# The router's matmuls of a two-layer block kernel with operands exchanged: gate weights stationary, tokens streaming, result turned back

## The chip, the cores and the metric

One core of one Trainium2 chip. The metric is device microseconds for one execution of the whole program. Engines: TensorE (PE, with its weight loads as PEld), VectorE (DVE), ScalarE (ACT), GpSimd (POOL) and SyncE (SP), which here issues DMAs. Each engine executes its own list of instructions in order, and semaphores tie the lists together.

## The reference

Eight sequences of 1024 tokens of 256 values go through two layers. Each layer normalises the tokens and adds an attention and a feed-forward part to them. The first layer's feed-forward part is a mixture of eight experts, of which each token takes one, and the logits that choose it are what the change is about:

```python
xn = _layernorm(x)
x = x + _L0_attn_ref(xn, ...) + _L0_ffn_ref(xn, ...)

def _L0_ffn_ref(x, router_w, router_b, expert_w, expert_b):
    xt = x.reshape(b * s, h)                       # h = 256
    logits = xt @ router_w + router_b              # 8 experts
    probs = jax.nn.softmax(logits, axis=-1)
    gate = jnp.max(probs, axis=-1)
    idx = jnp.argmax(probs, axis=-1)
    out_all = jnp.einsum('th,ehd->ted', xt, expert_w) + expert_b[None, :, :]
    e_out = jnp.take_along_axis(out_all, idx[:, None, None], axis=1)[:, 0, :]
    y = gate[:, None] * e_out
```

The second layer has a hyperbolic attention with a learned metric (`met1`, `met2`) and a dense feed-forward part (`ffn1`, `gelu`, `ffn2`). Everything is float32 at the interface.

## The kernel before

**Blocks and periods.** The work is 16 blocks (`BLOCKS`, L45), one for each layer and sequence: 0 and 1 are first-layer blocks, then a second-layer block and a first-layer block take turns, and 14 and 15 are of the second layer. A block's attention has 16 heads in four groups, and a group is a period: 64 periods. In a period TensorE computes the scores of its group (`score`, L896), ScalarE their exponentials (L1101), TensorE the product with the values (`product`, L914: four heads in four column strips of 32, 17 columns of weights each). At the same time the row maxima of the next period are computed (`max`, L924, reduced on VectorE at L1236); at the end they are joined, turned (`max_turn`, L995) and sent by SyncE's DMA (L829) into rows of `qstack`, for which the first score of the next period waits. The queries and keys of two periods ahead (`qk`, L982) are written in the same way into the stacks by 12 DMAs (L822, L824).

**Fills.** All else is put between these: for the next block the normalisation, its transposes (`ln_turn`, L934, four to a bank of 512 columns, copied by ScalarE into `srcT`), and for a first-layer block the router and the expert tiles. `srcT` holds the tokens with the 256 values on the partitions, in two chunks (`KC` = 2) of 128.

**The router.** `router_stages` (L125) is the chain router, route_a, route_b, route_c, rank, rank_a, rank_b, scatter. The router's matmuls (L951 to L954) take 128 tokens of one chunk as stationary weights and stream the gate's eight columns: eight token tiles of two chunks, and 64 columns of one bank as the result, a token to a partition. VectorE adds the bias (L1364) into `logit`. route_a takes the maximum (L1370) and the difference, ScalarE the exponential (L1148); route_b and route_c make the one-hot rows; rank is two matmuls on TensorE (L959, L960) that count tokens of each expert; rank_a and rank_b turn the counts into places on VectorE (to L1445); scatter is eight indirect DMAs on GpSimd (L1685). SyncE's first tile_in (L855 to L862) waits for the scatter's landing, and then loads the tile's expert weights and tokens; what comes later in SyncE's list waits behind it.

**The order.** No order is written out by hand. `stages` (L525) gives nine streams of stages with due times (`spread`), and `Desk` (L401) merges them into one list: it keeps a clock for each engine, made of `PE_COST` (L213) and `AFTER` (L217), puts a TensorE stage when what it `needs` (L260) is done and its due time is the earliest, and puts stages of other engines as soon as they are ready. Three PSUM banks at a time can hold fills (`HOLD`, L58), of seven. Every engine's program walks this one list and picks its own parts. `needs` has no clause for scatter; for rank it names route_c, for tile_in the scatter. The router costs 1.9 on TensorE and 0.25 on VectorE in these tables.

Of the kernel before, what the change touches and what calls it, by code (L numbers as in the profile page):

```python
# [17 lines left out]
P = 128  # L18
# [4 lines left out]
TT = T // P  # L23
KC = D // P
NE = 8
# [5 lines left out]
HALF = 512  # L31
# [54 lines left out]
def max_diagonal(n, t, half):  # L86
# [7 lines left out]

FILLS = ("ln_turn", "hy_turn", "values", "router", "qk", "heads", "max_turn", "o_turn",
         "o_proj", "rank", "tile_turn", "expert", "met1", "met2", "ffn1", "ffn2", "fold", "fold_bias", "up_turn")
# [28 lines left out]
def router_stages(bi):  # L125
    return [(kind, (bi,)) for kind in ("router", "route_a", "route_b", "route_c", "rank", "rank_a", "rank_b", "scatter")]

# [77 lines left out]
def width_of(kind, args):  # L205
    if kind == "score":
        return (HALF - first_col(*args[:3])) / HALF
    if kind == "product":
# [4 lines left out]
PE_COST = {"ln_turn": 0.46, "hy_turn": 0.46, "heads": 0.46, "rank": 0.12, "tile_turn": 0.23, "o_turn": 0.46, "up_turn": 0.46,  # L213
           "max_turn": 0.12, "fold": 0.9, "fold_bias": 0.7, "router": 1.9, "values": 0.9, "qk": 0.9, "expert": 0.9, "met1": 0.9,
           "met2": 0.9, "ffn1": 0.9, "ffn2": 0.9, "o_proj": 0.9}
# [4 lines left out]
    "fold": [("act", 0.6)], "fold_bias": [("dve", 0.2)], "high": [("act", 1.6), ("dve", 1.9)], "high_bias": [("dve", 1.5)],  # L220
    "router": [("dve", 0.25)], "expert": [("dve", 0.45)], "met1": [("act", 0.69)], "met2": [("act", 0.69), ("dve", 0.5)],
    "ffn1": [("dve", 0.7)], "ffn2": [("dve", 0.7)],
# [37 lines left out]
def needs(kind, args):  # L260

    a = args[0] if args else 0
    if kind == "score" and args[1:] == (0, 0, 0):
        return [("max_turn", (a,))]
    if kind == "product":
        n, hq, kt = args
# [16 lines left out]
    if kind == "qk":  # L283
        bi, quad = divmod(a, NQ)
# [22 lines left out]
    if kind == "router":  # L307
        return [("ln_turn", (a, 3))] + ([("qk_rest", (0, 1))] if a == 0 else [])
    if kind == "route_c":
        return [("route_b", args)] + ([("combine", (earlier_l0(a, 2), 3))] if earlier_l0(a, 2) is not None else [])  # L310
# [3 lines left out]
    if kind == "tile_in":  # L314
        bi, j = args
# [4 lines left out]
    if kind == "expert":  # L320
        bi, j = args
# [4 lines left out]
    if kind == "gather":  # L326
        bi, t = args
# [39 lines left out]
    if kind in ALONE:  # L367
# [5 lines left out]
ALONE = {"ln_rstd": "ln_var", "ln_bias": "ln_rstd", "hy_clip": "ln_turn", "hy_square": "hy_clip", "hy_b": "hy_a",  # L373
         "hy_c": "hy_b", "hy_d": "hy_c", "route_a": "router", "route_b": "route_a", "o_x0": "o_proj",
         "ln_var": "ln_stats", "rank_a": "rank", "rank_b": "rank_a", "high_bias": "fold_bias"}
# [205 lines left out]
def signals(kind, args):  # L581
# [28 lines left out]
    "hy_scale": [("dve_log", 1)], "hy_turn": [("pe_fill", 1), ("act_fill", 1)],  # L610
    "router": [("pe_fill", 1), ("dve_fill", 1)], "rank": [("pe_fill", 1), ("dve_rank", 1), ("dve_fill", 1)],
    "rank_a": [("dve_rank", 5)], "rank_b": [("dve_rank", 12)], "scatter": [], "gather": [], "tile_in": [],
# [263 lines left out]
def tensor_program(pe, c, o):  # L876
    s = c.sem
# [3 lines left out]
    for at, (kind, args, i, pieces) in enumerate(o.stages):  # L881
        last = i == pieces - 1
        if (kind, args) in o.bank:
            bank = c.bank[o.bank[kind, args]]
# [4 lines left out]
        if kind == "score":  # L889
            n, hq, kt, j = args  # L890
            slot, c0 = n % SLOTS, first_col(n, hq, kt)
            if (hq, kt, j) == (0, 0, 0):
                pe.wait_ge(s[f"max_in{slot}"], 48 * (n // SLOTS + 1))
                if n == 0:
# [3 lines left out]
                      start=True, stop=True).then_inc(s["pe_scores"], 1)  # L898
        elif kind == "product":
            n, hq, kt = args  # L900
            bi, quad = divmod(n, NQ)
# [11 lines left out]
            for j in range(QH):  # L913
                m = pe.matmul(c.pv[32 * j:32 * j + VC, c0:HALF], c.values[bi % 2][:, kt, QH * quad + j, :],  # L914
                              c.prob[o.rank["score", (n, hq, kt, 3)] // QH % 2][:, j, c0:HALF],
                              start=(kt == 0), stop=(kt == key_tiles(n, hq) - 1))
            m.then_inc(s["pe_product"], 1)
        elif kind == "max":
            n, j, t, half = args
# [9 lines left out]
        elif kind in ("ln_turn", "hy_turn"):  # L929
            bi, t2 = args  # L930
# [6 lines left out]
        elif kind == "values":  # L937
            bi, t2 = args
# [9 lines left out]
        elif kind == "router":  # L948
            bi, = args
            pe.wait_ge(s["act_fill"], o.after("act_fill", "ln_turn", bi, 3))  # L950
            for t in range(TT):  # L951
                for k in range(KC):
                    m = pe.matmul(bank[:, t * NE:(t + 1) * NE], c.srcT[bi % 2][:, k, t * P:(t + 1) * P], c.rw[:, k, :],
                                  start=(k == 0), stop=(k == KC - 1))  # L954
            m.then_inc(s["pe_fill"], 1)
# [125 lines left out]
def scalar_program(act, c, o):  # L1081
    s = c.sem
# [7 lines left out]
    for at, (kind, args, i, pieces) in enumerate(o.stages):  # L1090
# [58 lines left out]
        elif kind == "hy_c":  # L1149
            act.wait_ge(s["dve_hy"], o.before("dve_hy", 4, "hy_c", *args) + 1)  # L1150
            act.activation(c.small[:, 8, :], c.small[:, 6, :], ACT.Ln).then_inc(s["act_ln"], 1)
        elif kind == "o_turn":
            act.wait_ge(s["pe_fill"], o.after("pe_fill", "o_turn", *args))
# [65 lines left out]
def vector_program(dve, c, o):  # L1219
# [7 lines left out]
    for at, (kind, args, i, pieces) in enumerate(o.stages):  # L1227
# [122 lines left out]
        elif kind == "values" and layer_of(args[0]) == 0:  # L1350
# [5 lines left out]
                              ALU.add).then_inc(s["dve_fill"], 1)  # L1356
        elif kind == "router":
            bi, = args
            dve.wait_ge(s["pe_fill"], o.after("pe_fill", "router", bi))
            if bi == 0:  # L1360
                dve.wait_ge(s["pool_const"], POOL_CONSTS)
                dve.wait_ge(s["weights_first"], 16 * FIRST_WEIGHTS)
                dve.wait_ge(s["act_warm"], 1)
            dve.tensor_tensor(c.logit[:], bank[:, 0:TT * NE].rearrange("p (t n) -> p t n", t=TT),  # L1364
                              c.rb[:].rearrange("p (o n) -> p o n", o=1).to_broadcast((P, TT, NE)),
                              ALU.add).then_inc(s["dve_fill"], 1)
        elif kind == "route_a":
            had = o.before("dve_route", 2, "route_a", *args)
            dve.wait_ge(s["dve_fill"], o.after("dve_fill", "router", *args))
            dve.tensor_reduce(c.lmax[:], c.logit[:], AX, ALU.max).then_inc(s["dve_route"], 1)  # L1370
# [435 lines left out]
```

## Time and profile before

| | |
|---|---|
| median of three runs | 4186.89 us |
| lowest, highest | 4177.78, 4190.60 us |
| the profiled execution | 4192.43 us |
| its span | 4190.5 us |
| TensorE busy | 3928.0 us (94%) |
| VectorE, ScalarE, GpSimd busy | 2891.0, 2368.9, 762.4 us |
| mean granted clock of TensorE | 0.968 |

The profile is of one execution. A row of the timeline names start, duration, engine, line and operation, then output and inputs, and in brackets the idle time before it and what ended it. Matmuls overlap, so what a group of them takes is read from the start of its first to the start of the next group, and not from their durations. The granted clock is a share of 2.4 GHz; 0.50 is 1.2 GHz.

### The profile page before, as it was taken

Reading aid. Unit: us, or ns where it says so; the run is one execution under the profiler, and the core shown is the slowest. Engines: PE = TensorE matmul, PEld = TensorE weight load, DVE = VectorE, ACT = ScalarE, POOL = GpSimd, SP = SyncE. Lnnn points to the kernel's source line nnn. Section 1 sums busy time; section 2 is a strip of 40 time slices with the busy share of each in tenths; the row PEclk is TensorE's granted clock in tenths of the full one; section 3 lists DMA queues with packets and bytes.
Section 4 is the critical chain, followed back from the end, with each engine's and each line's share of the span. In section 5 each row is a group of like instructions: output and inputs, shape, how many; then the busy total and the mean of one; then the engine's idle time right before and its main releaser. Section 6 shows DMA issues by size and latency. Waiting matters only on the chain.

```text
span 4190.5 us, 60136 instructions
## 1 busy us (share of the span) xinstructions
PE 3928.0 (94%) x21728; PEld 1881.6 (45%) x21728; DVE 2891.0 (69%) x6182; ACT 2368.9 (57%) x4441; POOL 762.4 (18%) x832
## 2 busy tenths in 40 slices
PE   6898999899999899998999989999899999999997
PEld 3444544345444454344544445434454444544442
DVE  5776487575776767766777658776587665776773
ACT  2564466454566546565565655656456564566665
POOL 2312211222110221102211022111321112111100
PEclk7998999999999999999999999999999999999999
DMA  6444231342332432333332432324232442211210
GB/s 177 81 76 92 54 63 33 73 90 56 60 46 65 84 47 38 52 72 78 43 51 44 79 70 36 51 58 81 57 43 41 78 85 50 34 34 21 34 19 11
DMA packets 159191, 247.00 MB, mean 59 GB/s; under 512 B 32176, under 2 KB 83632, under 8 KB 157616
## 3 DMA queue, kind: packets, MB, share of 16 engines
q1 hardware_dynamic: 152272, 225.60, 29.4%
q0 software_dynamic: 6144, 16.79, 1.4%
q8 instruction: 173, 2.83, 0.3%
q10 hardware_dynamic: 480, 0.79, 0.1%
q14 instruction: 122, 1.00, 0.1%
HBM read 96.01 MB, written 44.83 MB: 34 GB/s over the span
## 4 chain that ended last, share of the span: by engine, by line
PE 76%; issue 5%; ACT 5%; DMA 5%; DVE 4%; SPq 3%; POOL 2%; POOLq 0%; DVEq 0%; ACTq 0%
PE pv L914 17%; PE bank L896 15%; PE bank L924 13%; PE bank L1045 5%; PE bank L1035 5%; PE bank L982 4%; PE bank L1027 3%; PE bank L1011 2%; PE bank L1019 2%; PE bank L971 2%; ACT prob L1101 2%; DVE maxes L1236 2%; PE bank L944 1%; SPq L822 1%; PE bank L990 1%
## 5 line engine op out<-in xcount | busy, mean ns | idle before, releaser
L1101 ACT ACTIVATE prob<-bank 128x512 f32<-128x512 f32 (+3 forms) x3584 | 1851.6, 552 | 1334.3 <-PE bank L896 1319.9
L1236 DVE TENSOR_REDUCE maxes<-bank 128x1 f32<-128x512 f32 (+3 forms) x3584 | 2030.6, 624 | 503.4 <-PE bank L924 360.3
L896 PE MATMUL bank<-qstack,kstack 99*128 99x512 bf16 (+3 forms) x3584 | 1181.5, 364 | 70.4 <-DMA qstack<-mpart 35.2
L924 PE MATMUL bank<-kstack,qstack 96*128 96x512 bf16 (+3 forms) x3584 | 1046.7, 363 | 41.7 <-DVE maxes L1236 21.8
L914 PE MATMUL pv<-prob,values 128*17 128x512 f32 (+3 forms) x7168 | 880.8, 564 | 39.5 <-POOL prob L1645 19.0
L896 PEld LDWEIGHTS bank<-qstack,kstack 99*128 99x128 bf16 x3584 | 322.7, 98 | 909.3 <-ACT prob L1101 334.6
L924 PEld LDWEIGHTS bank<-kstack,qstack 96*128 96x128 bf16 x3584 | 346.0, 99 | 421.6 <-DVE maxes L1236 82.4
L1645 POOL TENSOR_SCALAR_AFFINE_SELECT prob<-prob 128x512 f32<-128x512 f32 x256 | 168.8, 660 | 811.0 <-ACT prob L1101 810.8
L914 PEld LDWEIGHTS pv<-prob,values 128*17 128x17 f32 x7168 | 119.3, 95 | 358.7 <-issue 180.6
L1045 PE MATMUL bank<-wcon,hid 128*128 128x256 f32 x1024 | 264.5, 386 | 4.5 <-ACT hid L1172 3.4
L1035 PE MATMUL bank<-normT,wexp 128*128 128x256 f32 x1024 | 264.9, 382 | 1.7 <-ACT prob L1101 1.5
L1659 POOL TENSOR_SCALAR part<-rest 128x512 bf16<-128x512 f32 x128 | 79.9, 624 | 918.8 <-DVE rest L1481 912.9
L927 PE MATMUL bank<-causal,ident_bf 128*128 128x128 bf16 x1024 | 222.1, 225 | 0.0
L1045 PEld LDWEIGHTS bank<-wcon,hid 128*128 128x128 f32 x1024 | 194.9, 193 | 52.2 <-issue 5.0
L1655 POOL TENSOR_TENSOR rest<-rest,part 128x512 f32<-128x512 f32 x64 | 76.7, 1199 | 753.7 <-DVE part L1488 753.7
L1035 PEld LDWEIGHTS bank<-normT,wexp 128*128 128x128 f32 x1024 | 189.1, 190 | 47.6 <-ACT prob L1101 7.4
L1661 POOL TENSOR_TENSOR part<-rest,part 128x512 bf16<-128x512 f32 x128 | 148.1, 1157 | 10.7
L982 PE MATMUL bank<-srcT,w0qk 128*128 128x512 f32 x256 | 140.4, 638 | 1.1 <-ACT srcT L1117 1.1
L971 PE MATMUL bank<-w_tile,xT_tile 128*128 128x256 f32 x480 | 131.2, 397 | 0.5 <-ACT prob L1101 0.5
L927 PEld LDWEIGHTS bank<-causal,ident_bf 128*128 128x128 bf16 x1024 | 102.5, 100 | 64.8 <-issue 4.6
L982 PE MATMUL bank<-srcT,w1qk 128*128 128x512 f32 x256 | 129.7, 599 | 0.4 <-DVE maxes L1236 0.2
L1019 PE MATMUL bank<-normT,wm 128*128 128x512 f32 x256 | 119.7, 596 | 0.0
(181 smaller groups left out, 3192.0 us busy)
## 6 DMA issues: line engine op xcount, KB each, us to landing
qstack<-part SPq DMA_DIRECT2D x384, 128.0 KB, 6.2
kstack<-part SPq DMA_DIRECT2D x378, 128.0 KB, 6.5
w_tile<-in_expert_w SPq DMA_DIRECT2D x120, 384.0 KB, 3.1
x_tile<-sorted_x SPq DMA_DIRECT2D x120, 128.0 KB, 3.2
sorted_y<-y_tile SPq DMA_DIRECT2D x120, 128.0 KB, 1.7
acc<-in_x SPq DMA_DIRECT2D x8, 1024.0 KB, 5.4
x_scratch<-acc SPq DMA_DIRECT2D x32, 256.0 KB, 2.1
acc<-x_scratch SPq DMA_DIRECT2D x8, 1024.0 KB, 4.8
```

The costliest lines, as they stand in the source:

```text
L896: pe.matmul(bank[:, c0:HALF], c.kstack[slot][0:SROWS + MROWS, j, kt * P:(kt + 1) * P], c.qstack[slot][0:SROWS + MROWS, j, hq * HALF + c0:( ...
L914: m = pe.matmul(c.pv[32 * j:32 * j + VC, c0:HALF], c.values[bi % 2][:, kt, QH * quad + j, :], c.prob[o.rank["score", (n, hq, kt, 3)] // QH ...
L924: m = pe.matmul(bank[:, 0:width], c.qstack[slot][0:SROWS, j, t * P:(t + 1) * P], c.kstack[slot][0:SROWS, j, half * HALF:half * HALF + widt ...
L927: m = pe.matmul(bank[:, width - P:width], c.ident_bf[:], c.causal[:], start=False, stop=True)
L971: m = pe.matmul(bank[:, 0:D], c.xT_tile[:, k, :], c.w_tile[:, k, :], start=(k == 0), stop=(k == KC - 1))
L982: m = pe.matmul(bank[:], c.wqk[L][:, i, quad, :], c.srcT[bi % 2][:, i, half * HALF:(half + 1) * HALF], start=(i == 0), stop=last)
L1019: m = pe.matmul(bank[:], c.wm1[:, i, mt * P:(mt + 1) * P], c.normT[:, i, half * HALF:(half + 1) * HALF], start=(i == 0), stop=last)
L1035: m = pe.matmul(bank[:, i * QUARTER:(i + 1) * QUARTER], c.wexp[:, k, (2 * hp + i) * P:(2 * hp + i + 1) * P], c.normT[:, k, q * QUARTER:(q ...
L1045: m = pe.matmul(bank[:, half * D:(half + 1) * D], c.ffn_hidden()[:, ht, half * P:(half + 1) * P], c.wcon[:, ht, :], start=(ht == 0), stop= ...
L1101: act.activation(c.prob[step_ % 2][:, j, c0:HALF], bank[:, c0:HALF], ACT.Exp, scale=SCALE).then_inc(s["act_exp"], 1)
L1236: dve.tensor_reduce(c.maxes[n % 2][:, half, j, t:t + 1], bank[:, 0:width], AX, ALU.max, negate=True).then_inc(s["dve_max"], 1)
L1645: pool.affine_select(out=view, in_=view, compare_op=ALU.is_ge, fill=0.0, base=0, pattern=[[0, QH], [1, P]], channel_multiplier=-1).then_in ...
```

## The change

The gate's eight columns become the stationary weights, and the tokens stream: four matmuls (two chunks, two halves of 512 tokens), with the halves in two column strips of one bank, partitions 0 to 7 and 32 to 39. ScalarE copies the two strips into `turned`, and two new stages, `router_turn` 0 and 1, turn four tiles of 128 tokens each back, into a bank of their own; VectorE adds the bias for one half at a time. `turned` is also the buffer of the attention's output (`o_turn`, L1154). The tables get costs for the new stages, and route_a waits for the second turn.

```diff
-    return [(kind, (bi,)) for kind in ("router", "route_a", "route_b", "route_c", "rank", "rank_a", "rank_b", "scatter")]
+    first = [("router", (bi,)), ("router_turn", (bi, 0)), ("router_turn", (bi, 1))]
+    return first + [(kind, (bi,)) for kind in ("route_a", "route_b", "route_c", "rank", "rank_a", "rank_b", "scatter")]
...
-           "max_turn": 0.12, "fold": 0.9, "fold_bias": 0.7, "router": 1.9, "values": 0.9, "qk": 0.9, "expert": 0.9, "met1": 0.9,
+           "max_turn": 0.12, "fold": 0.9, "fold_bias": 0.7, "router": 0.9, "router_turn": 0.4, "values": 0.9, "qk": 0.9, "expert": 0.9, "met1": 0.9,
...
-    "router": [("dve", 0.25)], "expert": [("dve", 0.45)], "met1": [("act", 0.69)], "met2": [("act", 0.69), ("dve", 0.5)],
+    "router": [("act", 1.2)], "router_turn": [("dve", 0.25)], "expert": [("dve", 0.45)], "met1": [("act", 0.69)], "met2": [("act", 0.69), ("dve", 0.5)],
...
+    if kind == "router_turn":
+        return [("router", args[:1])] + ([("router_turn", (a, 0))] if args[1] else [])
+    if kind == "route_a":
+        return [("router_turn", (a, 1))]
...
             pe.wait_ge(s["act_fill"], o.after("act_fill", "ln_turn", bi, 3))
-            for t in range(TT):
-                for k in range(KC):
-                    m = pe.matmul(bank[:, t * NE:(t + 1) * NE], c.srcT[bi % 2][:, k, t * P:(t + 1) * P], c.rw[:, k, :],
-                                  start=(k == 0), stop=(k == KC - 1))
+            for k in range(KC):
+                for half in range(2):
+                    m = pe.matmul(bank[32 * half:32 * half + NE, :], c.rw[:, k, :],
+                                  c.srcT[bi % 2][:, k, half * HALF:(half + 1) * HALF], start=(k == 0), stop=(k == KC - 1))
+            m.then_inc(s["pe_fill"], 1)
+        elif kind == "router_turn":
+            bi, half = args
+            pe.wait_ge(s["act_fill"], o.after("act_fill", "router", bi))
+            rows = slice(32 * half, 32 * half + NE)
+            for t in range(4):
+                m = pe.transpose(bank[:, t * NE:(t + 1) * NE], c.turned[rows, t * P:(t + 1) * P], c.ident[rows, rows])
             m.then_inc(s["pe_fill"], 1)
...
+        elif kind == "router":
+            act.wait_ge(s["pe_fill"], o.after("pe_fill", "router", *args))
+            act.copy(c.turned[0:NE, :], bank[0:NE, :])
+            act.copy(c.turned[32:32 + NE, :], bank[32:32 + NE, :]).then_inc(s["act_fill"], 1)
...
-            dve.tensor_tensor(c.logit[:], bank[:, 0:TT * NE].rearrange("p (t n) -> p t n", t=TT),
-                              c.rb[:].rearrange("p (o n) -> p o n", o=1).to_broadcast((P, TT, NE)),
+            dve.tensor_tensor(c.logit[:, 4 * half:4 * half + 4, :], bank[:, 0:4 * NE].rearrange("p (t n) -> p t n", t=4),
+                              c.rb[:].rearrange("p (o n) -> p o n", o=1).to_broadcast((P, 4, NE)),
                               ALU.add).then_inc(s["dve_fill"], 1)
```

## Rows read from the trace of the kernel before

**Rows 1.** Page, part 4: shares of the chain that ended last.

```profile
PE 76%; issue 5%; ACT 5%; DMA 5%; DVE 4%; SPq 3%; POOL 2%; POOLq 0%; DVEq 0%; ACTq 0%
```

**Rows 2.** The router's line: duration ns min/median/max, first and last start us.

```profile
L953 PE MATMUL bank<-rw,srcT x256: 171/256/361, 23.4 to 3229.4; 128*128 128x8 f32 x128
```

**Rows 3.** Stretches: from:to, us, busy of PE, PEld, DVE, ACT, POOL; clock; DMA.

```profile
162.10:165.50 3.40, 3.40 (x13) 1.25 (x14) 2.70 (x6) 0.50 (x3) 0.63 (x1) 0.50 0.09 27
2720.93:2724.42 3.49, 3.49 (x34) 3.49 (x33) 0.95 (x2) 0.69 (x1) 0.00 (x0) 1.00 0.00 0
2725.50:2728.90 3.40, 3.40 (x14) 0.59 (x12) 2.12 (x6) 1.04 (x3) 1.82 (x2) 0.50 0.00 0
3219.00:3225.00 6.00, 6.00 (x36) 2.97 (x35) 3.71 (x6) 4.79 (x10) 0.00 (x0) 1.00 0.00 0
3230.70:3234.10 3.40, 3.40 (x13) 0.59 (x12) 2.16 (x7) 1.14 (x3) 1.76 (x2) 0.50 0.00 0
```

**Rows 4.** The chain that ended last, 2685 to 2766 us: start us, us, what.

```profile
2721.09 3.47 PE bank L953 x32
...
2734.40 0.03 PE bank L959
...
2743.43 0.18 DVE tile_ex L1445
...
2754.67 2.40 DMA sorted_x<-tok,place
...
2758.77 0.56 SPq L829
...
2760.01 2.22 DMA qstack<-mpart
...
2762.36 1.01 PE bank L896 x2
```

**Rows 5.** Stretches of block 10, columns as in rows 3.

```profile
2720.93:2743.61 22.68, 22.65 (x128) 10.21 (x126) 17.16 (x54) 11.49 (x21) 1.82 (x2) 0.92 0.00 1
2756.00:2762.40 6.40, 0.05 (x2) 0.07 (x2) 2.81 (x5) 0.00 (x0) 1.46 (x2) 0.79 0.40 122
```

**Rows 6.** Timeline: scores after the gaps, first and last of four.

```profile
1750.90 0.58 PE L896 MATMUL bank<-qstack,kstack 99*128 99x512 bf16 x1 [7.79 <-DMA qstack<-mpart]
...
3267.40 1.01 PE L896 MATMUL bank<-qstack,kstack 99*128 99x512 bf16 x2 [6.32 <-DMA qstack<-mpart]
```

**Rows 7.** Timeline of TensorE, 3219 to 3224 us: transposes, and a product.

```profile
3219.05 1.47 PE L934 MATMUL bank<-ident,tok 128*128 128x128 f32 x12
3220.36 0.38 PE L896 MATMUL bank<-qstack,kstack 99*128 99x512 bf16 x1
...
3222.84 1.05 PE L914 MATMUL pv<-prob,values 128*17 128x512 f32 x8
3223.82 0.39 PE L896 MATMUL bank<-qstack,kstack 99*128 99x512 bf16 x1
```

**Rows 8.** ScalarE's copy of a bank; timeline of VectorE's addition and max reductions.

```profile
L1154 ACT COPY turned<-bank x64: 575/585/598, 315.7 to 4179.4; 128x512 f32<-128x512 f32 x64
...
2724.60 0.23 DVE L1364 TENSOR_TENSOR logit<-bank,rb 128x64 f32<-128x64 f32 x1 [2.72 <-PE bank L953]
...
2744.12 1.88 DVE L1236 TENSOR_REDUCE maxes<-bank 128x1 f32<-128x512 f32 x3
```

**Rows 9.** Timeline: ends of the second periods of blocks 0 and 4.

```profile
206.42 0.84 PE L914 MATMUL pv<-prob,values 128*17 128x384 f32 x4 [6.22 <-POOL prob L1645]
...
1225.58 1.83 SPq L829 DMA_DIRECT2D qstack<-mpart  x3
...
1230.69 0.60 PE L896 MATMUL bank<-qstack,kstack 99*128 99x512 bf16 x2
```

**Rows 10.** First-layer block's first score to the next's; columns as in rows 3.

```profile
1358.10:1875.80 517.70, 489.32 (x2724) 233.72 (x2722) 361.91 (x768) 292.20 (x549) 94.43 (x99) 0.97 0.31 57
2382.10:2886.70 504.60, 481.88 (x2711) 231.23 (x2709) 357.71 (x763) 291.89 (x548) 95.57 (x99) 0.98 0.32 58
```

More of the change, by code:

```diff
@@ L87, in max_diagonal @@
     return layer(n) == 0 and half == t // 4
-FILLS = ("ln_turn", "hy_turn", "values", "router", "qk", "heads", "max_turn", "o_turn",
+FILLS = ("ln_turn", "hy_turn", "values", "router", "router_turn", "qk", "heads", "max_turn", "o_turn",
          "o_proj", "rank", "tile_turn", "expert", "met1", "met2", "ffn1", "ffn2", "fold", "fold_bias", "up_turn")
@@ L373 @@
 ALONE = {"ln_rstd": "ln_var", "ln_bias": "ln_rstd", "hy_clip": "ln_turn", "hy_square": "hy_clip", "hy_b": "hy_a",
-         "hy_c": "hy_b", "hy_d": "hy_c", "route_a": "router", "route_b": "route_a", "o_x0": "o_proj",
+         "hy_c": "hy_b", "hy_d": "hy_c", "route_b": "route_a", "o_x0": "o_proj",
          "ln_var": "ln_stats", "rank_a": "rank", "rank_b": "rank_a", "high_bias": "fold_bias"}
@@ L610 @@
     "hy_scale": [("dve_log", 1)], "hy_turn": [("pe_fill", 1), ("act_fill", 1)],
-    "router": [("pe_fill", 1), ("dve_fill", 1)], "rank": [("pe_fill", 1), ("dve_rank", 1), ("dve_fill", 1)],
+    "router": [("pe_fill", 1), ("act_fill", 1)], "router_turn": [("pe_fill", 1), ("dve_fill", 1)], "rank": [("pe_fill", 1), ("dve_rank", 1), ("dve_fill", 1)],
     "rank_a": [("dve_rank", 5)], "rank_b": [("dve_rank", 12)], "scatter": [], "gather": [], "tile_in": [],
@@ L1356, in vector_program @@
                               ALU.add).then_inc(s["dve_fill"], 1)
[L1357 to L1360, printed above, removed]
+        elif kind == "router_turn":
+            bi, half = args
+            dve.wait_ge(s["pe_fill"], o.after("pe_fill", "router_turn", bi, half))
+            if (bi, half) == (0, 0):
                 dve.wait_ge(s["pool_const"], POOL_CONSTS)
@@ L1368, in vector_program @@
             had = o.before("dve_route", 2, "route_a", *args)
-            dve.wait_ge(s["dve_fill"], o.after("dve_fill", "router", *args))
+            dve.wait_ge(s["dve_fill"], o.after("dve_fill", "router_turn", *args, 1))
             dve.tensor_reduce(c.lmax[:], c.logit[:], AX, ALU.max).then_inc(s["dve_route"], 1)
```

## The prediction

> **What bounds the kernel now.** I read the page's chain first. TensorE makes up 76% of the chain that ended last [rows 1], so a microsecond taken from TensorE should count, unless the stage it is taken from ends on something else. So the second thing to read is the stage, not the average. The router (L953) runs eight times, once for each first-layer block: 256 recorded matmuls, 32 a time [rows 2]. One of them, in the period that starts at 2685 us, occupies TensorE from 2720.93 to 2724.42: 3.49 us for matmuls of eight columns each, at the full clock [rows 3].
>
> Third, what comes behind it. After the router the granted clock falls to 0.50 for 3.40 us. It does so after seven of the eight routers, for 3.4 us, once for 6.8; the eighth stands in the start-up, where the clock is low much of the time. First, last and the one followed here are shown [rows 3]. 3.40 us at 1.2 instead of 2.4 GHz is work for 1.70 us, so a router costs TensorE about 3.49 + 1.70 = 5.2 us.
>
> Fourth, what ends that period. The chain goes from the router over the rank matmul (L959), the end of the ranking on VectorE (L1445), eight indirect DMAs on GpSimd (scatter, L1685), their landing at 2757.07, and then SyncE's queue: the first tile_in waits for that landing, and queued behind it is the DMA of the row maxima (L829), for which the first score of the next period waits [rows 4]. TensorE stands from 2756.0 to 2762.4: 0.05 us busy in 6.40 [rows 5]. The same wait, released by the same DMA, ends four periods (blocks 6, 8, 10, 12), 7.79 us the first time, 6.32 the last [rows 6]. (Blocks are numbered by the one that is being attended.) In these four what counts is the **latency from the router to the scatter**, and not how much TensorE has to do.
>
> **The change, part by part.** *The router's matmuls.* Removed: 16 matmuls in 32 passes, 3.49 us. Added: four of 512 columns with eight columns of weights, two halves of the tokens going to two column strips of the array. No row shows exactly that. The nearest is the product (L914): four such matmuls in four strips (8 passes) hold TensorE from 3222.84 to 3223.82, 0.98 us, of which two passes of 512 columns in series are 0.86 (0.43 each, as one pass of a strip starts 0.43 us after the other; estimate) and 0.12 is what surrounds them [rows 7]. Two halves side by side and two chunks of the contraction in series: 2 x 0.86 + 0.12 = 1.85 us. If the strips did not run side by side, 4 x 0.86 = 3.4. I take 1.85, since the product does run side by side.
>
> *The turns.* Added: two groups of four transposes. Twelve transposes hold TensorE from 3219.05 to 3220.36, 0.109 us each [rows 7]; four are 0.44, with a start 0.5. Low end: 0.1 for a group, since only eight columns stream; high end: 0.9, if each goes in two passes. I take 0.5, two groups 1.0. The Trainium skill (TensorEngine Tiling (Array Packing), Key Properties) says that a change of tiling mode drains the array, which speaks against this change, as it adds three such places; the 0.12 us around the product, which is such a change each time, is all that the trace leaves for it, and at that price the three are under 0.4 us a router.
>
> *TensorE's account for one router:* 1.85 + 1.0 - 3.49 = -0.6 us (bounds -1.4 and +1.7), and the half-clock stretch. The new matmuls are of the form of qk's (L982), which stand in stretches at clock 1.00, as that from 3219 to 3225 us [rows 3]; so I expect the low stretch behind the router to go: -1.7 (bound 0). Together -2.3 us.
>
> *ScalarE.* Added: two copies of 512 columns. The same operation from a whole bank takes 0.585 us [rows 8]; that it has eight partitions and not 128 I take to change nothing, so 1.17. ScalarE is busy 11.5 of 22.7 us there [rows 5]; its queue has exponentials behind the copies, for whose banks the scores wait, and that is covered as long as TensorE has fills. Without the cover it costs up to 1.2.
>
> *VectorE.* One addition of 0.23 us becomes two [rows 8]: +0.22. Each new wait on this queue (for the two turns) holds up the max reductions behind it, and these free the banks of the max matmuls.
>
> *The chain.* Before, the router's last matmul released the logits. Now: matmuls 1.85, copies 1.17, turn 0.5, addition 0.23, turn 0.5, addition 0.23, and some 0.3 us for each of four hand-overs (estimate): 5.7 us at least against 3.7 (3.49 and 0.23), and at each hand-over a place in an in-order queue; a product ahead on TensorE (0.98), or max reductions ahead on VectorE (three in 1.88 [rows 8]) can be waited for each time. So the one-hot is ready 2 to 6 us later in terms of other work done. What hides that: VectorE. From the router's start to the end of the ranking it is busy 17.16 of 22.68 us [rows 5], with the max reductions between the steps. The planner will put more of those ahead of the ranking. Three of them (1.88 us) stand behind its end now [rows 8]. If all three go ahead: 17.16 + 0.22 + 1.88 = 19.3 of work. Idle time was 5.52; 1.64 of it goes with the shorter router, about 1.0 with the half-clock stretch (VectorE idles 1.28 of its 3.40 [rows 3]), and some 0.5 comes back at the turns: 3.4. Sum 22.7, as before. So in the four periods that end on this chain I forecast **0** each, between -3 (nothing moves ahead and the 2.3 and more counts) and +4 (the latency of 6 is hidden only by 2). The 2.3 us that TensorE saves there go into the gap of [rows 5].
>
> Will the maxima's DMA get ahead of tile_in? Then the 6 us of gap would go. I think not: `needs` has no clause for scatter, so the planner takes it as ready at once, and puts tile_in close behind the ranking, while max_turn comes a dozen of scores later. That order is not near a turning point.
>
> *The other routers.* In block 4 the maxima's DMA is issued from 1225.58 for 1.83 us, lands some 1.9 later (estimate, after the 2.22 of [rows 4], which has a hand-over in it), at 1229.3, and the score follows at 1230.69 without a gap [rows 9]; some 1 us can be gained before the DMA binds: -1. The router of block 1 stands upstream of a product that waits 6.22 us for a mask queued behind the scatter on GpSimd [rows 9]; its ranking is far behind the router, on TensorE's work, so I give it -2. The one at 767 us is TensorE's own: -2. The start-up: 0. Sum: 4 x 0 - 1 - 2 - 2 = **-5 us**.
>
> *The order of all else.* The planner's costs for the router change, so the order behind it does. How much that can move is seen where blocks hold the same work: a second-layer block and the first-layer block before it take 517.7 us in one place and 504.6 in another [rows 10]. The later ones repeat, and I take them to fall back into the same pattern; +-8 us for this.
>
> The profiled execution took 4192.4 us (span 4190.5); the median of the runs is 4186.9, 5.5 below. -5 gives 4187.4 for a profile, and 4182 for the median.
>
> **The rivals.** *Faster:* the ranking keeps its place among the max reductions, and the chain gets shorter by TensorE's 2.3 us in all seven periods: -16 us, 4171. For it: a chain that runs through TensorE from the router to the rank matmul, 2721 to 2734 [rows 4]. Against it: the two turns, which the planner cannot place before their copies.
>
> *Slower:* the added latency takes the place of the saving. Place: the router-to-scatter chain of the four periods. Price: 6 us of hand-overs less some 1 that stays of TensorE's saving, 5 x 4 = 20 and the other blocks 0: 4207. It decides from the point at which the max reductions run out before the ranking, so that VectorE stands idle for the turns.
>
> *The strips do not overlap:* TensorE +1.0 instead of -0.6, the chain +1.6 longer in four periods, the clock still better: about +5, 4192.
>
> *The clock stays low:* the turns stand a few microseconds behind the router, and behind them or between them the clock falls as it does now. The 1.70 us are lost as before; in the four periods this lengthens the chain by some 0.7 (VectorE's 1.0 of idle time less what it makes up), in the other three it costs about as much: -5 + 7 x 0.7 = 0, 4187. Against it: twelve transposes in a row, 1.3 us, stand in a stretch at clock 1.00 [rows 3, 7]. The Trainium skill (TensorE: Matmul & The Clock Gate, Part 4: PE-mode transpose) says that the full clock does not engage for transposes; by it the stretch with twelve of them should not have been at 1.00, and the trace disagrees.
>
> *Another pattern:* two of the later pairs fall back to 512 to 518 us: +15 to +25, 4205.
>
> **How the numbers follow.** Forecast 0.38; strips 0.06 and clock 0.07, both within the bound too; faster 0.26; slower 0.14; another pattern 0.09. About 0.3% (12.6 us) is what a measurement of this kernel can tell from no change; so faster 0.26, same 0.51, slower 0.23. Range: from -5 with -3 x 4 and -8, that is -25, to -5 with +4 x 4 and +12: 4161 to 4210.
>
> **What would show it.** Right: the router's matmuls hold TensorE for 1.8 to 2.0 us, two passes starting together; the granted clock stays at 1.00 behind them; the copies take 0.58 each; the gap before the first score in blocks 6 to 12 is 7 to 10 us, still released by the DMA of the maxima, and the router-to-score distance is 41 us or so, as now (2721 to 2762). Wrong: a gap that is gone, which means that SyncE's order has changed; a distance over 45; a pair span that differs from 505 by more than 5.

## The result, and the profile after

The changed kernel takes **4155.99 us** (median; 4152.80 to 4157.53), beside 4187.81 for the kernel before in the same comparison: a ratio of 0.9928, 95% interval 0.9912 to 0.9943. That is 32 us, below the range of the prediction. The profiled execution has a span of 4155.8 us, 34.7 less than before, and a mean granted clock of 0.976 (0.968).

First the router itself, in the second period of block 8 (the timeline; columns as in rows 7; TensorE, then ScalarE's copies and VectorE's additions). Before, a router took 3.49 us on TensorE (block 10, [rows 3]).

```profile
2182.44 1.89 PE L958 MATMUL bank<-srcT,rw 128*8 128x512 f32 x8
2184.26 0.60 PE L901 MATMUL bank<-qstack,kstack 99*128 99x512 bf16 x2
...
2187.85 0.41 PE L966 MATMUL bank<-ident,turned 8*128 8x8 f32 x4
2188.19 0.39 PE L901 MATMUL bank<-qstack,kstack 99*128 99x512 bf16 x1
...
2190.47 0.41 PE L966 MATMUL bank<-ident,turned 8*128 8x8 f32 x4
2190.81 0.39 PE L929 MATMUL bank<-kstack,qstack 96*128 96x512 bf16 x1
...
2184.37 0.57 ACT L1167 COPY turned<-bank 8x512 f32<-8x512 f32 x1 [1.14 <-PE bank L958]
2184.96 0.58 ACT L1168 COPY turned<-bank 8x512 f32<-8x512 f32 x1
...
2189.10 0.18 DVE L1381 TENSOR_TENSOR logit<-bank,rb 128x32 f32<-128x32 f32 x1
...
2190.91 0.19 DVE L1381 TENSOR_TENSOR logit<-bank,rb 128x32 f32<-128x32 f32 x1 [0.43 <-PE bank L966]
```

The router holds TensorE for 1.82 us (2182.44 to 2184.26), each turn for 0.34. The logits are whole at 2191.10, 8.7 us behind the router's start; before it was 3.9 (2720.93 to 2724.83, [rows 3, 8]). The clock behind three of the routers (stretches; columns as in rows 3):

```profile
1680.70:1688.00 7.30, 7.30 (x46) 2.37 (x45) 5.89 (x12) 5.19 (x9) 1.77 (x2) 1.00 0.00 0
2182.40:2195.00 12.60, 12.60 (x72) 4.38 (x72) 10.00 (x21) 7.73 (x14) 1.77 (x2) 1.00 0.00 1
3198.00:3212.00 14.00, 14.00 (x76) 4.89 (x76) 11.35 (x24) 8.11 (x15) 1.77 (x2) 1.00 0.00 0
```

It stays at 1.00 behind all seven routers outside the start-up; before it fell behind all seven [rows 3].

Now the end of that period: SyncE's queue and TensorE at the first score of the next period (the timeline).

```profile
2211.21 1.82 SPq L834 DMA_DIRECT2D qstack<-mpart  x3
...
2231.34 0.36 SPq L865 DMA_DIRECT2D w_tile<-in_expert_w  x1
...
2216.47 1.03 PE L1047 MATMUL bank<-normT,wexp 128*128 128x256 f32 x4
2217.33 0.60 PE L901 MATMUL bank<-qstack,kstack 99*128 99x512 bf16 x2
```

Set it beside [rows 4, 6]. Before, SyncE issued tile_in first and the maxima's DMA behind it, and TensorE stood for 6 to 8 us. Now **the maxima's DMA (L834) is issued 20 us ahead of tile_in (L865)**, and the score follows its neighbour without a gap, 34.9 us behind the router (before 41.4). The same order stands in the second periods of blocks 4, 6, 8 and 12. In block 10 tile_in is still ahead, but the router starts 13.9 us into the period and not 35.6, so the order costs nothing there: TensorE idles 1.04 us in that period instead of 7.38.

Where the time went, by stretches (up to the first score; blocks 0 and 1; 2 to 5; 6 to 13; 14), first of before, then of after. Columns as in rows 3.

```profile
0.00:93.33 93.33, 55.34 (x203) 31.04 (x204) 47.16 (x137) 18.22 (x16) 24.56 (x58) 0.73 0.73 190
93.33:561.77 468.44, 423.87 (x2482) 214.82 (x2481) 320.57 (x757) 250.79 (x542) 110.69 (x126) 0.94 0.38 76
561.77:1603.87 1042.10, 986.62 (x5458) 474.27 (x5457) 727.20 (x1541) 585.49 (x1098) 195.87 (x207) 0.97 0.32 59
1603.87:3635.62 2031.75, 1935.57 (x10847) 929.33 (x10846) 1432.51 (x3047) 1167.82 (x2188) 381.99 (x397) 0.98 0.32 58
```

```profile
0.00:98.33 98.33, 53.32 (x194) 28.17 (x195) 50.46 (x143) 20.06 (x19) 28.11 (x62) 0.77 0.69 180
98.33:562.88 464.55, 416.73 (x2448) 206.78 (x2449) 319.00 (x755) 252.15 (x544) 107.20 (x122) 0.94 0.39 77
562.88:1576.57 1013.69, 968.68 (x5434) 464.20 (x5433) 721.61 (x1538) 585.98 (x1101) 196.26 (x206) 0.99 0.32 61
1576.57:3600.16 2023.59, 1937.50 (x10795) 918.09 (x10796) 1438.78 (x3055) 1168.88 (x2196) 378.63 (x396) 0.98 0.32 58
```

This is not where I looked for it. The blocks 6 to 13, with the four gaps, give 8 us: their second-layer blocks gain 30 (271.9, 270.9, 269.9, 269.9 us become 260.4, 262.8, 266.3, 262.9), and the first-layer blocks between lose 22 (7, 9 and 11: 6.0, 7.1 and 9.4 longer). Blocks 2 to 5 give 28, of which 18 are TensorE's busy time (clock 0.97 to 0.99) and 10.5 its idle time. These are single executions: where two kernels below have the same list, such stretches differ by 8.2 us (from the start to block 4, before and experiment 3: 1093.3 and 1085.1) and by 3.2 us (blocks 6 to 13, before and experiment 7), so a few us in one of them are no finding. Among the idle time is a wait in block 2 that I had not looked at (waits of TensorE, 692 to 847 us in before, then 691 to 835 in after: how long, times, longest):

```profile
PE bank L896 <- DMA qstack<-mpart: 7.9, 1, 7.9
PE bank L924 <- DMA kstack<-part: 3.4, 1, 3.4
```

```profile
PE bank L929 <- DVE maxes L1253: 2.5, 2, 2.2
...
```

Two things changed at once, then: the operations, and the list in which the planner hands all stages to the queues. The experiments pull them apart.

### The profile page after: what moved, and what is told of

The parts are those of the page before. It is cut to its first block, busy times and chain, and to the rows that moved or that the text cites. A ratio compares the mean times of both kernels' runs of the same rounds, so it can differ in the third digit from the quotient of the medians.

```text
span 4155.8 us, 59910 instructions
## 1 busy us (share of the span) xinstructions
PE 3902.4 (94%) x21600; PEld 1847.8 (44%) x21600; DVE 2892.3 (70%) x6190; ACT 2373.6 (57%) x4457; POOL 759.5 (18%) x832
## 4 chain that ended last, share of the span: by engine, by line
PE 76%; DMA 5%; DVE 5%; ACT 5%; issue 3%; SPq 3%; POOL 2%; POOLq 0%; DVEq 0%; ACTq 0%
PE pv L919 17%; PE bank L901 16%; PE bank L929 13%; PE bank L1057 5%; PE bank L1047 5%; PE bank L994 4%; PE bank L1039 3%; PE bank L1031 3%; PE bank L1023 3%; ACT prob L1113 2%; PE bank L983 2%; DVE maxes L1253 2%; PE bank L949 2%; SPq L827 1%; DMA out<-acc 1%
## 5 line engine op out<-in xcount | busy, mean ns | idle before, releaser
L1559 DVE TENSOR_TENSOR hid<-bank,bexp 128x512 f32<-128x512 f32 x128 | 87.5, 684 | 46.5 <-PE bank L1047 46.4
```

## The experiments

**1. The new list with the old operations.** From the changed kernel: its list with the turns struck out; matmuls, addition and semaphores of the router as before.

```diff
-        self.stages, self.bank, self.bank_before = desk.order, desk.bank, desk.bank_before
+        self.stages = [x for x in desk.order if x[0] != "router_turn"]
...
-            for k in range(KC):
-                for half in range(2):
-                    m = pe.matmul(bank[32 * half:32 * half + NE, :], c.rw[:, k, :],
-                                  c.srcT[bi % 2][:, k, half * HALF:(half + 1) * HALF], start=(k == 0), stop=(k == KC - 1))
...
+            for t in range(TT):
+                for k in range(KC):
+                    m = pe.matmul(bank[:, t * NE:(t + 1) * NE], c.srcT[bi % 2][:, k, t * P:(t + 1) * P], c.rw[:, k, :],
+                                  start=(k == 0), stop=(k == KC - 1))
```

> The changed kernel's list of stages, with the two turns struck out of it, and the router computed as in the kernel before (32 passes of eight columns, one addition on VectorE at the router's place, no copies on ScalarE). Theory A (SyncE's order): in the new list the maxima's DMA stands ahead of the first tile_in, so the 6 us gaps are gone although the router is the old one; about 4170, between the two kernels. Theory B (TensorE's time): the router's 1.6 us and the low clock behind it are back, and with them the whole gain: 4185 to 4190. Theory C (the list elsewhere fell better, in blocks 2 to 5): blocks 2 to 5 keep their 28 us, 4160 to 4165. In all three the granted clock is low again behind the routers.

Measured: 4173.66 us beside 4191.41, ratio 0.9962 (0.9947 to 0.9976). Of the gain of 0.72%, 0.38% comes with a list alone, with not one instruction changed. The time is nearest to theory A's 4170; B falls, and of C so much stands that blocks 2 to 5 keep most of their 28 us. The gaps are gone (idle time of block 6's second period 1.7 us, before 9.8), blocks 2 to 5 take 1020.4 us. One thing was unexpected: the old router's matmuls do not always bring the clock down (stretches behind the routers of blocks 4 and 6):

```profile
1193.10:1196.50 3.40, 3.40 (x14) 1.44 (x17) 2.58 (x6) 1.08 (x2) 1.77 (x2) 0.51 0.00 0
1692.90:1704.00 11.10, 11.10 (x75) 6.32 (x74) 8.21 (x16) 5.14 (x9) 1.77 (x2) 1.00 0.01 2
```

It falls in four of seven places here.

**2. The old list with the new operations.** From the kernel before: the four matmuls, ScalarE's copies and the eight small turns; both turns stand ahead of route_a in the list, in the router's own bank, with one addition of 64 columns.

```diff
+        for x in desk.order:
+            first = desk.bank_before.get(x[:2]) if x[2] == 0 else None
+            for turn in [("router_turn", y[1], 0, 1) for y in (first, x) if y and y[0] == ("router" if y is first else "route_a")]:
+                if turn not in self.stages[-40:]:
+                    self.stages.append(turn)
+            self.stages.append(x)
```

> The list of stages of the kernel before, with the new router: streaming tokens, two copies, both turns close ahead of route_a into the router's own bank (one behind the other, ordered by a semaphore), one addition of 64 columns. Theory A: SyncE's order is the old one, so the gaps of 6 us before the first scores of four periods stay, and the shorter router only moves the chain: 0 to -2 us in each, 4180 to 4186. Theory B: TensorE's 1.6 us and the 1.7 of the low clock are saved at seven routers, less the turns: 4168 to 4172. Theory C: blocks 2 to 5 as before, 4180 to 4186. In all three no low clock behind the routers.

Measured: 4178.32 beside 4191.41, ratio 0.9969 (0.9957 to 0.9982): between theory A's numbers and B's, with A's gaps in place. The place of block 10 (timeline of TensorE and SyncE):

```profile
2708.13 1.89 PE L962 MATMUL bank<-srcT,rw 128*8 128x512 f32 x8
...
2711.28 0.88 PE L974 MATMUL bank<-ident,turned 8*128 8x8 f32 x8 [0.51 <-ACT turned L1175]
...
2747.80 1.01 PE L905 MATMUL bank<-qstack,kstack 99*128 99x512 bf16 x2 [6.28 <-DMA qstack<-mpart]
...
2743.39 0.36 SPq L869 DMA_DIRECT2D w_tile<-in_expert_w  x1
...
2744.28 1.83 SPq L838 DMA_DIRECT2D qstack<-mpart  x3
```

The order of SyncE and the gap are those of before [rows 4, 6]. The ranking ends 21.0 us behind the router (22.7), the next score comes at 39.7 (41.4), and the four periods are 1.5 to 2.6 us shorter. So the operations **shorten** the chain if their place in the list is close behind the router. The clock falls behind no router. Experiments 1 and 2 together make 0.9962 x 0.9969 = 0.9931, beside 0.9928 for the change, so the list and the operations add up.

**3. The order of one queue.** From the kernel before: SyncE's first tile_in of blocks 5, 7, 9, 11 and 13 is moved behind the next maxima's DMA; nothing else.

```diff
+def moved(order):
+    out = list(order)
+    for bi in L0_BLOCKS[3:]:
+        i = out.index(("tile_in", (bi, 0), 0, 1))
+        x = out.pop(i)
+        j = next(k for k in range(i, len(out)) if out[k][0] == "max_turn")
+        out.insert(j + 1, x)
+    return out
```

> The kernel before; only in SyncE's list the first tile_in of blocks 5, 7, 9, 11 and 13 is moved behind the next DMA of the maxima. Router, clock and every other engine's list as before. Theory A: the 6.3 to 7.8 us gaps go, 4 x 6 = 24 to 27 us, if nothing later takes them back: 4162 to 4168. Theory B and theory C: no change, 4184 to 4190.

Measured: 4170.54 beside 4191.41, ratio 0.9960 (0.9948 to 0.9971), a little above theory A's 4162 to 4168; B and C fall. Block 10 (timeline of SyncE and TensorE):

```profile
2734.53 1.81 SPq L839 DMA_DIRECT2D qstack<-mpart  x3
2739.68 0.36 SPq L870 DMA_DIRECT2D w_tile<-in_expert_w  x1
...
2737.76 0.89 PE L906 MATMUL bank<-qstack,kstack 99*128 99x512 bf16 x2
```

The score has no gap before it and comes 35.1 us behind the router. Each of the four periods is 6.0 to 6.4 us shorter, and the period behind it gives 2.1 to 4.3 of that back in new idle time: of 24.8 us in the four, 11.6 are left. That is most of a gain of 17 us (0.40%), for five moved stages.

**4. The same order taken back in the changed kernel.** tile_in of blocks 5, 7, 9, 11 and 13 directly behind scatter (11 stands there already).

```diff
+        x = ("tile_in", (bi, 0), 0, 1)
+        out.remove(x)
+        out.insert(out.index(("scatter", (bi,), 0, 1)) + 1, x)
```

> The changed kernel; only in SyncE's list the first tile_in of blocks 5, 7, 9 and 13 is moved back to directly behind the scatter, so ahead of the maxima's DMA. Theory A: the first score of four periods waits for the scatter's landing again, which comes 44 us behind the router where the maxima's DMA now goes out after 30: about 10 to 12 us more in each, 4195 to 4205. Theory B and theory C: 4154 to 4158.

Measured: 4203.67 beside 4191.41, ratio 1.0032 (1.0020 to 1.0045), within theory A's numbers; some 44 us more than the changed kernel by the two ratios. Block 8 (timeline):

```profile
2248.36 0.43 SPq L876 DMA_DIRECT2D x_tile<-sorted_x  x1
2248.83 1.83 SPq L843 DMA_DIRECT2D qstack<-mpart  x3
...
2252.35 1.01 PE L910 MATMUL bank<-qstack,kstack 99*128 99x512 bf16 x2 [10.13 <-DMA qstack<-mpart]
```

The gap is back, and larger: 10.13 us. The score comes 45.2 us behind the router (before 41.4), and the second periods of blocks 4, 6, 8 and 12 are 11.6, 11.9, 10.3 and 10.2 us longer than in the changed kernel. With this list and SyncE's old order the change is **slower** than the kernel before.

**5 and 6. The planner told that scatter needs the ranking.** The missing clause on which the prediction leaned, in the changed kernel and in the kernel before:

```diff
+    if kind == "scatter":
+        return [("rank_b", args)]
```

> The changed kernel with one clause more in the planner's needs: scatter waits for rank_b. Operations as in the changed kernel; only the merged list differs. Theory A (SyncE's order is most of it): the maxima's DMA ahead of the first tile_in in all five periods now (in the changed kernel in four), and GpSimd's list knows when the scatter can start: -2 to -8 us against the changed kernel, 4150 to 4158. Theory C (the list elsewhere decides): anything within 15 us of the changed kernel, either way.

Measured in the changed kernel: 4170.21 beside 4191.29, ratio 0.9949 (0.9932 to 0.9965). Theory A's 2 to 8 us of gain did not come; by the ratios it is 9 us slower than without the clause (0.9928), but the two intervals overlap. SyncE's order at the ends of the four periods is good in both, and blocks 6 to 13 take 2022.3 us, as without it (2023.6). Blocks 2 to 5 take 21 more:

```profile
556.42:1591.26 1034.84, 983.37 (x5438) 469.61 (x5439) 719.87 (x1541) 589.11 (x1103) 197.94 (x206) 0.98 0.32 60
```

> The kernel before with the same clause: scatter waits for rank_b. Router as before. Theory A: the maxima's DMA comes ahead of the first tile_in, the gaps of four periods go as in e3, and what e3 gave back in the period after (2 to 4 us each) is less, as the tiles are now planned for their true time: 4155 to 4170. Theory B (TensorE's time): no change, 4186 to 4192. The low clock behind the routers stays.

Measured in the kernel before: 4262.97 beside 4191.29, ratio 1.0164 (1.0147 to 1.0181), a miss by some 100 us. The maxima's DMA does get ahead of tile_in, as wanted, but the gap is 20.67 us; in each of blocks 4, 6, 8, 10 and 12 TensorE idles 22.3 us in that period. The end of block 10's second period (timeline of GpSimd, SyncE and TensorE):

```profile
2799.01 0.97 POOL L1687 DMA_INDIRECT sorted_x<-tok,place  x1 [2.03 <-issue]
2800.01 0.64 POOL L1661 TENSOR_SCALAR part<-rest 128x512 bf16<-128x512 f32 x1
2800.73 1.15 POOL L1663 TENSOR_TENSOR part<-rest,part 128x512 bf16<-128x512 f32 x1
...
2801.91 0.55 SPq L824 DMA_DIRECT2D qstack<-part  x1
...
2809.59 1.87 SPq L831 DMA_DIRECT2D qstack<-mpart  x3
...
2818.68 0.58 PE L898 MATMUL bank<-qstack,kstack 99*128 99x512 bf16 x1 [20.67 <-DMA qstack<-mpart]
```

The eight scatters stand in GpSimd's queue ahead of the last split (L1661, L1663) that a later period's stack needs, as they do in the kernel before (2754.67 and 2755.67 there). New is the place of the stack's twelve DMAs, from 2801.91 on: in SyncE's queue they now stand ahead of the maxima's, where before they stood behind (2760.70 and 2758.77). So the maxima wait for the scatter after all, by way of another queue. The Trainium skill (TensorE: Matmul & The Clock Gate, Architectural detail: the array is 16× 32×32, not 1× 128×128) says that each core of GpSimd takes its instructions strictly in order, and these rows agree: the split starts 0.03 us after the last scatter ends.

**7 and 8. How much a list is worth by itself.** The planner's cost of the router changed by 0.1: in the kernel before from 1.9 to 2.0, in the changed one from 0.9 to 0.8.

```diff
-"router": 1.9,
+"router": 2.0,
```

> The kernel before with nothing but the planner's cost of the router changed from 1.9 to 2.0. Operations the same; the merged list differs in the start and blocks 0 to 5, and repeats from block 6 on, where tile_in stays ahead of the maxima's DMA. It measures what any change of the list does by itself. Theory A: the four gaps stay; 4180 to 4200. Theory C: if the old list was unlucky in blocks 2 to 5, another falls better, 4165 to 4180.

Measured: 4203.13 beside 4191.29, ratio 1.0031 (1.0019 to 1.0042): 13 us slower, just above theory A's 4180 to 4200; C falls. The four gaps stand as before (8.8, 8.7, 7.3 and 7.1 us of idle time). Blocks 0 and 1 take 17 us more than in before; the other stretches differ by no more than equal lists do:

```profile
91.88:577.50 485.62, 422.94 (x2505) 216.95 (x2504) 325.78 (x757) 250.81 (x542) 109.88 (x126) 0.95 0.37 72
```

> The changed kernel with nothing but the planner's cost of the router changed from 0.9 to 0.8. Operations the same; the list differs. In blocks 4, 6, 8 and 12 the maxima's DMA stays ahead of tile_in. Theory A: 4150 to 4165. Theory C: the changed kernel's list was a lucky one, 4165 to 4185.

Measured: 4163.47 beside 4191.29, ratio 0.9929 (0.9913 to 0.9946), which can't be told from the changed kernel, as theory A has it; C falls. Inside, it differs: blocks 0 and 1 take 455.1 us (464.6 in the changed kernel), 6 to 13 take 2034.5 (2023.6). So two lists can reach the same time by different stretches, and a list that differs by a cost of 0.1 can move it by 13 us.

**9. Both single parts on the old list.** Experiments 2 and 3 together.

```diff
-        for x in desk.order:
+        for x in moved(desk.order):
```

> The list of the kernel before with both single parts at once: the change's operations (tokens moving, ScalarE's two copies, eight small turns, one addition) and SyncE's first tile_in of five blocks behind the next pair's maxima DMA. Alone they gave a ratio of 0.9969 and 0.9960, some 13 and 17 us below the kernel before. Theory A (the two gains lie in different places: the operations' in the router's slot and in the low clock, the order's in the gap at the end of the period, which then ends at the maxima's own DMA): they nearly add, 4155 to 4163 us, and with it nearly the whole 32 us of the change without its new list; gaps of 1 to 2.5 us in the four periods. Theory B (the shorter router only brought the gap's end forward, so its gain goes when the gap goes): 4166 to 4172 us, no better than the order alone. Theory C (what the new list did elsewhere, above all in blocks 2 to 5, which took 28 us less in the changed kernel, is needed for the rest): above 4163 with blocks 2 to 5 above 1030 us, where the changed kernel has 1014.

Measured: 4162.49 beside 4191.43, ratio 0.9934 (0.9922 to 0.9946). The parts alone make 0.9969 x 0.9960 = 0.9929, so they add up within the interval (theory A, at the upper end of its numbers), and B falls; of C only that much stands, that blocks 2 to 5 stay above 1030. Block 10 (timeline), then the stretches of blocks 2 to 5 and 6 to 13:

```profile
2723.66 1.81 SPq L848 DMA_DIRECT2D qstack<-mpart  x3
2728.55 0.36 SPq L879 DMA_DIRECT2D w_tile<-in_expert_w  x1
...
2726.89 0.63 PE L915 MATMUL bank<-qstack,kstack 99*128 99x512 bf16 x2 [0.23 <-DMA qstack<-mpart]
```

```profile
550.65:1589.32 1038.67, 979.59 (x5426) 464.63 (x5425) 727.41 (x1541) 588.28 (x1102) 195.87 (x207) 0.98 0.32 60
1589.32:3600.20 2010.88, 1924.23 (x10783) 917.50 (x10782) 1432.45 (x3047) 1172.48 (x2196) 381.80 (x397) 0.99 0.32 58
```

The score comes 33.6 us behind the router with a wait of 0.23 us. With the old list the gain lies where the two causes are: 20.9 us in blocks 6 to 13, and only 3.4 in blocks 2 to 5. The changed kernel has 8.2 and 28.4. The totals can't be told apart.

The profiled executions by stretch, us:

| | to first score | blocks 0, 1 | 2 to 5 | 6 to 13 | 14 | 15 |
|---|---|---|---|---|---|---|
| before | 93.3 | 468.4 | 1042.1 | 2031.8 | 295.5 | 259.4 |
| changed | 98.3 | 464.6 | 1013.7 | 2023.6 | 297.6 | 258.0 |
| 1 new list | 96.4 | 472.1 | 1020.4 | 2023.0 | 296.3 | 259.5 |
| 2 new operations | 92.4 | 464.9 | 1036.4 | 2028.3 | 295.4 | 259.7 |
| 3 SyncE's order | 91.2 | 465.7 | 1036.5 | 2017.0 | 295.5 | 259.4 |
| 4 order taken back | 95.9 | 465.2 | 1027.7 | 2060.4 | 296.1 | 259.4 |
| 9 operations and order | 90.8 | 459.8 | 1038.7 | 2010.9 | 295.5 | 260.5 |

## Why the prediction was wrong, step by step

*TensorE's account: right.* Router 1.82 us (forecast 1.85), turns 0.34 each (0.5), copies 0.57 and 0.58 (0.585), additions 0.18 and 0.19 (0.23 each). TensorE's balance for one router is 1.82 + 0.68 - 3.49 = -1.0 us, where I had -0.6. The two strips do run side by side, and the three changes of mode cost no more than I had left for them. The clock stays up, so the rivals of the strips and of the clock fall.

*The chain to the ranking: the delay is in the forecast's range by luck, and it is not what moves the ranking.* In the changed kernel the logits are whole 4.8 us later (8.7 for 3.9), within the 2 to 6 of the forecast, and the ranking ends 26.5 us behind the router instead of 22.7. Experiments 1 and 2 part the two causes (end of the ranking in block 8 of the changed kernel; router, logits and ranking there in experiment 1; logits and ranking in block 10 of experiment 2, whose router starts at 2708.13):

```profile
2208.75 0.17 DVE L1462 CAST tile_ex<-moved 128x16 int32<-128x16 f32 x1
```

```profile
2194.60 3.63 PE L963 MATMUL bank<-rw,srcT 128*128 128x8 f32 x32
...
2198.27 0.22 DVE L1374 TENSOR_TENSOR logit<-bank,rb 128x64 f32<-128x64 f32 x1 [2.71 <-PE bank L963]
...
2221.67 0.17 DVE L1455 CAST tile_ex<-moved 128x16 int32<-128x16 f32 x1
```

```profile
2712.20 0.23 DVE L1389 TENSOR_TENSOR logit<-bank,rb 128x64 f32<-128x64 f32 x1 [0.69 <-PE bank L974]
...
2728.94 0.17 DVE L1470 CAST tile_ex<-moved 128x16 int32<-128x16 f32 x1
```

With the new list and the old router the logits are whole after 3.9 us, and the ranking still ends only after 27.2. With the old list and the new router they are whole after 4.3, and the ranking ends after 21.0. So the operations end the ranking earlier in both lists, and VectorE's queue does hide their delay; it is the list that makes the ranking late, since it puts route_a 25 stages behind the router, where the old one has 5. Of the 4.8 us only 0.4 are left when the turns stand close behind the router (4.3 for 3.9). I had 5.7 us at least for that chain: no row showed the 0.3 us that I took for each hand-over, and in experiment 2 the addition starts 0.04 us after the turns' end (2712.16), and the turns take 0.88 us together, not 1.0. Experiment 4 shows what the later ranking would have cost: the second periods of blocks 6, 8 and 12 take 83.1, 82.9 and 82.9 us, with 80.6, 77.0 and 77.0 before, that is 2.5 to 5.9 more each. My slower rival had such a cost, but from the hand-overs, which it is not; that this kernel takes 4203.67 us where the rival has 4207 is luck, as blocks 2 to 5 and block 10 gain there what the rival does not have.

*"Will the maxima's DMA get ahead of tile_in? I think not … That order is not near a turning point."* **This is the step that failed.** I argued from one clause of the planner, and from a distance in the old list: tile_in 47 stages behind the router, max_turn 69. In the new list (block 6) max_turn stands at 67, the end of the ranking at 61 instead of 44, and tile_in at 101: not a step past max_turn but past the whole next stack. The prediction named the sign by which this would be seen, a gap that is gone, and it was there. Its price is measured three times: 0.40% alone (experiment 3), some 44 us in the changed kernel (experiment 4), and together with the operations practically the whole change (experiment 9). Experiments 4 and 9 frame the miss: without the order the time is 4203.67, well inside the range; with the operations and the order, and the old list for the rest, it is 4162.49, at its lower end.

The planner's own clocks, which `stages` of the two kernels gives, tell why tile_in moved (block 6; the planner's us, not the chip's). The planner takes the scatter as landed 12 us after its clock for GpSimd: 9 of work and 3 of landing. In the old list that clock is 11 us behind TensorE's when the scatter is put (1688.1 and 1699.1), so the scatter counts as landed 1 us later, and tile_in follows at once. In the new list the second split of the stack stands ahead of the scatter and not behind it; GpSimd's clock has caught up (1690.5 and 1690.6), the scatter counts as landed 12 us later, and by then the maxima and the next stack are put. With only that landing put 11 us earlier, the changed planner, with nothing timed on the chip, writes tile_in ahead of max_turn again (places 66 and 68). So "ready at once" hung on a lag of the planner's GpSimd clock, which I did not look at.

*The four periods at 0 each.* With the old order gone, they gave 9.4, 4.4 and 4.4 us in blocks 6, 8 and 12; the periods behind them gave 4.9, 4.0 and 3.4 back. In block 10, where the router comes early, they are 15.4 and 8.0. The operations alone, with the order of before, gave 1.5 to 2.6 each and 13 us in all; the ranking ends earlier there by 1.7, which is the mechanism of the rival *faster* (-16, 4171). So with the order of before, and the turns close behind the router, that rival would have been nearer than the forecast.

*The order of all else: ±8 us was too small.* The new list made blocks 2 to 5 shorter by 21.7 us with the old operations (experiment 1), and blocks 7, 9 and 11 longer by 6.3, 3.0 and 11.1 there. A cost changed by 0.1 moved one stretch by 17 us (experiment 7); a clause that changed nothing clear where it was meant to gain moved another by 21 (experiment 5). I had measured this term by two later pairs that hold the same work [rows 10], 13 us apart, and then took less than that. The pairs did not show the early blocks, which move most. The upper end of the range has +12 for this term where the text has 8; the miss is at the other end.

What stays open: which of the moved stages makes blocks 2 to 5 shorter and 7, 9 and 11 longer. Both go with the list, since experiment 1 has them; no single stage was tested.

## What to carry to other kernels

Where a planner writes the order, a changed cost or a new stage is two changes: the operations, and a new list for every queue. Price them apart, by running the new operations in the old order and the old operations in the new one. And where a gap ends on a DMA, look at what stands ahead of it in its queue before pricing the chain that releases it: here five moved stages were worth about as much as the operations (17 us and 13, with intervals that overlap), and a better order in one queue is lost if the same wait comes back through another (experiment 6).

## What the runs showed of the hardware

The clock behind the old router was not what it seemed. The same 32 matmuls end in, or are followed by, a stretch at 1.2 GHz in 7 of 7 places in the kernel before and in experiment 7, in 6 of 7 in experiment 3, in 5 in experiment 6 and in 4 in experiment 1; the new form in none of 42, in six kernels. In blocks 10 and 12 of the kernel before, TensorE was busy throughout ahead of the fall [rows 3]. The Trainium skill (TensorE: Matmul & The Clock Gate, HAM oscillation — how this bites in real kernels) tells of a clock that falls because TensorE waits for data; here it did not wait, so that is not the cause in these places. What tells the places with a fall from those without one was not tried.
